# Weighted values of four pairs at once behind the scores, with six places for the probabilities

### What is the reference?

```python
xn = _layernorm(x, axis=-1)
# attention: 16 heads of 8, 256 tokens, causal
scores = jnp.einsum('bhqd,bhkd->bhqk', q, k) / math.sqrt(hd)
scores = jnp.where(causal, scores, -jnp.inf)
attn = jax.nn.softmax(scores, axis=-1)
out = jnp.einsum('bhqk,bhkd->bhqd', attn, v)
...
# experts: top 2 of 8, gated, and a shared one
y = jnp.einsum('eth,ehd->etd', jax.nn.silu(h1) * h3, w2)
out = jnp.einsum('etd,te->td', y, cw)
out = out + jax.nn.silu(xf @ sw1) * (xf @ sw3) @ sw2
...
x = x + attention(xn) + ffn(xn)
```

### Which lines change?

The scores of a beat come first. The outputs are taken in beats 5, 9 and 13 and in beat 1 of the next pass, for four pairs (two calls) each time, between the scores and the mask product of that beat; before, one call stood ahead of the scores in beats 3, 5, ..., 15 and in beat 1. `pt` has six places in place of four; as 16 is no multiple of 6, the place is counted over all beats.

```diff
-    SLOTS = 4
-    LAG = 2
+    SLOTS = 6
...
-                diag = pt[:, p % SLOTS, :, 0:2 * P]
+                diag = pt[:, (BEATS * g + p) % SLOTS, :, 0:2 * P]
...
-                nc.scalar.activation(pt[:, p % SLOTS], A[:, :, 0:3 * P], ACT.Exp, scale=SCALE).then_inc(exp_done, 1)
+                nc.scalar.activation(pt[:, (BEATS * a + p) % SLOTS], A[:, :, 0:3 * P], ACT.Exp, scale=SCALE).then_inc(exp_done, 1)
...
-                        pr = pt[:, pair % SLOTS, j % 2, :].rearrange("p (c q) -> p c q", q=P)
+                        pr = pt[:, (BEATS * a + pair) % SLOTS, j % 2, :].rearrange("p (c q) -> p c q", q=P)
...
                 for b in range(BEATS):
 
+                    score_products(n, a, b)
                     if b == 1 and finish:
-                        pair_outputs(f, BEATS - LAG)
-                    if pairs and b % 2 == 1 and b >= 3:
+                        pair_outputs(f, BEATS - 4)
+                        pair_outputs(f, BEATS - 2)
+                    if pairs and b in (5, 9, 13):
+                        pair_outputs(a, b - 5)
                         pair_outputs(a, b - 3)
-                    score_products(n, a, b)
                     if own:
                         mask_scores()
```

### What did one profiled run look like?

How to read it: one execution, slowest core, us unless ns; L and a number is a source line. 1 busy time by engine, 2 the same in 40 slices (tenths; PEclk the granted TensorE clock), 3 DMA queues, 4 the chain that set the end, 5 groups by cost and what they waited for, 6 DMA issues and landing times.

```text
span 944.9 us, 22398 instructions
## 1 busy us (share of the span) xinstructions
PE 830.7 (88%) x7800; PEld 637.0 (67%) x7800; DVE 679.8 (72%) x1979; ACT 484.6 (51%) x842; POOL 513.9 (54%) x629
## 2 busy tenths in 40 slices
PE   4588989989889998999889999999989999989783
PEld 3566666767767676777667676767767676767562
DVE  6777777777686787777887787777876766766334
ACT  4412555555545455555555465555545555555540
POOL 4671556567464755657464655657454454534451
PEclk9999999999999999999999999999989999999996
DMA  7424051423315142333415142333415151422114
GB/s 204 123 71 117 22 133 35 101 65 92 88 43 117 55 118 79 94 104 88 119 54 128 55 126 71 92 107 90 106 48 124 36 131 41 110 63 58 47 37 134
DMA packets 103821, 83.30 MB, mean 88 GB/s; under 512 B 13919, under 2 KB 86757, under 8 KB 103712
## 3 DMA queue, kind: packets, MB, share of 16 engines
q1 hardware_dynamic: 94496, 64.92, 27.4%
q0 software_dynamic: 9216, 16.94, 5.6%
HBM read 31.30 MB, written 25.33 MB: 60 GB/s over the span
## 4 chain that ended last, share of the span: by engine, by line
PE 47%; DVE 33%; issue 9%; ACT 5%; POOL 4%; DMA 1%; DVEq 0%; POOLq 0%; ACTq 0%
PE Bk L1369 6%; PE Sc L1242 6%; PE A L1235 6%; DVE mx L952 5%; DVE bhid L988 4%; DVE bhid L985 4%; PE Y L1272 3%; PE M L1318 3%; DVE mx L951 3%; PE Bk L1357 3%; PE Bk L1347 2%; PE M L1185 2%; DVE res L1013 2%; PE Bk L1349 2%; ACT xghi L662 2%
## 5 line engine op out<-in xcount | busy, mean ns | idle before, releaser
L496 POOL TENSOR_SCALAR_AFFINE_SELECT pt<-pt 128x512 f32<-128x512 f32 x256 | 165.7, 647 | 320.8 <-ACT pt L643 320.5
L643 ACT ACTIVATE pt<-A 128x768 f32<-128x768 f32 x256 | 207.9, 812 | 89.9 <-PE A L1235 86.2
L480 POOL DMA_INDIRECT ychoice<-ysb,yidx x160 | 158.8, 992 | 41.7 <-issue 40.0
L952 DVE TENSOR_REDUCE mx<-Sc 128x2 f32<-128x512 f32 x256 | 174.1, 680 | 0.0
L951 DVE TENSOR_REDUCE mx<-Sc 128x2 f32<-128x256 f32 x256 | 107.7, 421 | 91.8 <-PE Sc L1242 91.5
L1235 PE MATMUL A<-qst,kst 32*128 32x256 f32 x1024 | 129.4, 329 | 19.0 <-DVE mx L952 15.0
L1228 PE MATMUL Sc<-kst,qst 32*128 32x256 f32 x1024 | 134.1, 341 | 7.4 <-DVE mx L952 6.3
L1242 PE MATMUL Sc<-later,ident_r 128*128 128x256 f32 x512 | 134.6, 346 | 0.0
L1235 PEld LDWEIGHTS A<-qst,kst 32*128 32x128 f32 x1024 | 78.5, 185 | 73.5 <-issue 59.3
L470 POOL DMA_INDIRECT byexp<-xn,slot_u x112 | 109.3, 976 | 31.3 <-issue 27.1
L1242 PEld LDWEIGHTS Sc<-later,ident_r 128*128 128x128 f32 x512 | 80.1, 197 | 36.2 <-issue 4.3
(11 more groups left out here) (206 smaller groups left out, 1615.5 us busy)
## 6 DMA issues: line engine op xcount, KB each, us to landing
xgb<-byexp SPq DMA_DIRECT2D x160, 65.0 KB
qst<-qkhi SPq DMA_DIRECT2D x64, 128.0 KB
kst<-qkhi SPq DMA_DIRECT2D x64, 128.0 KB
yl<-ychoice SPq DMA_DIRECT2D x26, 256.0 KB, 3.4
qst<-qklo SPq DMA_DIRECT2D x32, 128.0 KB
kst<-qklo SPq DMA_DIRECT2D x32, 128.0 KB
res<-in_L_attn_x SPq DMA_DIRECT2D x16, 256.0 KB, 3.0
out<-res SPq DMA_DIRECT2D x16, 256.0 KB, 2.3
```

The source lines that it names most:

```text
L480: nc.gpsimd.indirect_dma_start(out=ychoice[:], in_=ysb[k % 2][:, u, :], in_offset=None, out_offset=bass.IndirectOffsetOnAxis(ap=yidx[n % 2 ...
L496: nc.gpsimd.affine_select(out=diag, in_=diag, compare_op=ALU.is_ge, fill=0.0, base=0, pattern=[[0, 2], [0, 2], [1, P]], channel_multiplier ...
L643: nc.scalar.activation(pt[:, p % SLOTS], A[:, :, 0:3 * P], ACT.Exp, scale=SCALE).then_inc(exp_done, 1)
L952: nc.vector.reduce_max(own[:, QT * s + 1, j0:j0 + 2], Sc[:, :, 2 * P:4 * P], AX.X).then_inc(max_done, 1)
```

### What were the times without the change?

| | us |
|---|---|
| median of 3 runs (lowest, highest) | 945.6 (943.88, 951.74) |
| profiled execution: own time | 946.67 |
| its span | 944.9 |
| TensorE matmul busy | 830.7 (88%) |
| TensorE weight load busy | 637.0 (67%) |
| VectorE busy | 679.8 (72%) |
| ScalarE busy | 484.6 (51%) |
| GpSimd busy | 513.9 (54%) |
| mean granted clock of TensorE | 0.982 |
| idle ahead of the output products (L1272), span | 4.3 |
| idle ahead of the scores by key (L1235), span | 19.0, 15.0 of it for VectorE's reduction L952 |

### What was expected?

The prediction took TensorE to bound the kernel, 830.7 of 944.9 us busy. It summed 945.6 - 6.4 (joined bursts) - 3 (mask wait) + 5 (scores waiting for VectorE) = 941 us, between 928 and 956.

### Did it help?

Change in run time: +5.0%.

The changed kernel takes 994.2 us (median of 4 runs, 991.69 to 994.9) against 947.3 us of the kernel before, measured beside it. The ratio is 1.0503, with a 95% interval of 1.0462 to 1.0544: slower by 5%.

What follows compares the result with a forecast made beforehand.

Steps and rivals of the forecast that it cites:

- TensorE bounds the kernel: Whole span: TensorE busy 830.7 of 944.9 us, with almost no idle time ahead of the outputs, 4.3 us.
- Joining two bursts keeps 0.10 us: Changeovers around joined output bursts on TensorE: 0.10 us net kept per joined burst, 64 of them, 6.4 us saved.
- Scores no longer wait behind GpSimd's mask, 3 us: Second beat: scores no longer stand behind outputs waiting for GpSimd's mask, where most of 4.3 us idle lies; 3 us saved.
- The fourth beat's scores wait 0.54 us for VectorE, and the other three uncovered beats hardly wait, 5 us in all: Beats left without outputs: scores wait for VectorE's reduction, others under 0.1 us; 0.3 us in 16 groups, 5 us added.
- The way to the slower side: All 64 uncovered beats' scores wait about 0.3 us for VectorE: 19 us added, no join savings, some 960 us; slower-by-over-1% chance 0.21.

### Why was the prediction wrong?

The main cause of the 5%: the change took one call of outputs (0.79 us of TensorE) out of each of the beats 3, 7, 11 and 15 (the light beats), in which the outputs cost nothing, and put it into the beats 1, 5, 9 and 13 (the heavy beats), in which a second call costs 0.30 to 0.66 us. It has two parts, which a run with extra work separates. With zero-valued products of the same size added in the light beats alone the kernel took 977 us against 994 us for the change: these 17 us are what the lower clock cost, as nothing but TensorE's idleness was filled, the heavy beats kept their lengths, and above all beats that had held low clock got shorter. The other 31 us (977 against 946 before) are outputs moved from free to paid time. By the ratios to the kernel before (1.050 and 1.034) the parts are 16 and 32 us.

Point by point:

- **TensorE bounds the kernel.** This was taken from an average, 88% busy, and of the beats that the change touched it holds only for those that now carry the outputs. With it the sum let the move itself cost nothing but the joins: what a call takes was to be saved in one beat and paid in another. It was paid, 31.5 us in all, and not saved. In a group with the full clock, beats 2 and 3 together took 6.67 us with outputs and 6.65 without, beats 14 and 15 6.23 and 6.23; the eight beats that hold the light ones, taken two by two like this, gave back 0.15 us for four calls. There VectorE, which works through its list in order, sets when TensorE may go on: in the fourth beat of that group it had no idle time over 0.04 us in the last 5.5 us before the next beat's scores could start. TensorE looked fully busy because the outputs filled that very time.
- **Joining two bursts keeps 0.10 us.** Right, and a little small: a joined burst took 1.43 us against 1.58, so 0.15 us, 10 us in 64 joins. It is already contained in what the heavy beats cost.
- **Scores no longer wait behind GpSimd's mask, 3 us.** The wait went: the idle time ahead of the output products fell from 4.3 us to 0.0. But the scores by key now stood still for 8.3 us in 12 gaps for which the profile names no releaser, and all twelve are at the scores of that same second beat, where the kernel before has none. So the wait moved, and the 3 us were not gained; what those gaps wait for stays open.
- **The fourth beat's scores wait 0.54 us for VectorE, and the other three uncovered beats hardly wait, 5 us in all.** This is the step that failed, together with the premise in the first point: the price of leaving four beats of a group without outputs was put at 5 us, and the move cost 31 us and the clock 17. The wait in the fourth beat was there, 0.62 us; the sum had gone on with 0.3 us for it without a reason. But the prediction looked at one of VectorE's results, the maxima, and only at the moment at which the scores would start. TensorE then meets VectorE again within the same beat, for the experts' hidden rows (wait 19.9 us before, 31.5 after), the shared expert's (3.9 to 12.0), the low parts of the projections (0.3 to 7.0). Whatever it gained by leaving out the outputs it lost at the next of these. The wait for the maxima alone decides nothing: a kernel with two pairs at a time between the scores and the mask product waited 25.0 us for them, more than the changed kernel's 23.9, and took 947.8 us.
- **The way to the slower side** was described as a wait at the scores of all light beats, 19 us and 960 us. The direction and the beats were right, but the waits were more than those at the scores, and the price was too low. The clock was in neither.
- **The clock.** Not in the sum at all. The changed kernel stood at 0.96 from 100 to 900 us, the kernel before at 0.99. After ten microseconds in which TensorE was busy for 8.26, with no gap over 0.58 us ahead of a matmul, it fell to 1.2 GHz, and eight matmuls took 2.08 us in place of 1.16. With the light beats filled it stood at 1.00. With the same work in the heavy beats it stood at 0.97, and the kernel took 1031 us. The Trainium skill, in TensorE: Matmul & The Clock Gate, Part 1: The HAM clock gate, says that "the default state is throttled, and activity releases the throttle", with 1.2 and 2.4 GHz as the two levels; these runs agree as far as they go: both levels appear, and more activity in the light beats keeps the upper one, though the same activity in the heavy beats hardly does.

Ruled out by runs: the six places (with them alone 946.7 us, ratio 1.000), the place between scores and mask (two pairs at a time there took 947.8 us, ratio 1.0025), and the mask product that the outputs delay: with four pairs at once behind the mask VectorE waited less for it than in the kernel before (85.8 against 91.5 us), and the kernel took 993 us. With four pairs at once ahead of the scores it took 1004 us; why it is 10 us more than in the other two positions stays open. Its trace has two waits that the changed kernel hardly has, 7.1 us for ScalarE's copy of the experts' results and 4.3 us ahead of the output products.

The split of 31 and 17 us rests on two ways that agree: the beat lengths (1.97 us more per group in the heavy beats than in the kernel with two pairs at a time behind the scores, 31.5 us in 16 groups) and the run with extra work in the light beats. It is good to a few us, as the extra work could itself have cost a little somewhere.

### What carries over to other kernels?

When two engines meet in every beat, small independent work of one of them is worth most in the beats that the other sets the length of; spread it evenly or put it just there, and judge a move by the length of both beats, the one it leaves and the one it enters. An engine that is 88% busy need not be the limit in the beat in question: its filling work hides the wait, so ask for every wait of that beat, not for the next one, what would be left when the filling is gone. Where an engine's clock follows its activity, idle time that costs nothing in its own beat can be paid for in another, and a kernel can get faster by work that computes nothing, if that stands where the engine would wait anyway.

### What did the runs show of the hardware?

- Adding 1,024 matmuls made the kernel 17 us faster (994 to 977 us), as the granted clock from 100 to 900 us rose from 0.96 to 1.00.
- The clock fell to 1.2 GHz without any long wait: in the ten microseconds before, matmuls were under way for 8.26 us and no gap ahead of a matmul was over 0.58 us. Later in the same group ten microseconds had 6.13 us busy and a gap of 1.26 us, and the clock stayed. So the busy time of one stretch did not tell whether the clock would fall.
- A low clock in the first 100 us cost nothing here. The kernel with six places alone was granted 0.62 in them and the kernel before 1.00, yet their spans are 941.6 and 944.9 us. Nineteen runs of the kernel before fall into two sets by mean clock: eight at 0.939 to 0.946, with a median of 947.0 us, and eleven at 0.978 to 0.990, with 946.2 us. So the mean clock of a run is read by stretch, not as one number.
